# Attention loop with grouped weights and deferred low parts, and the first norm's low parts of one half on GpSimd

## What was changed

In VectorE's program the loop over the tiles is written out in a new order: the shared weights are made for groups of 2, 2, 3 and 1 tiles by one operation each, and the low parts g_lo come later, the last of them inside the first norm. TensorE's program splits `upper_rows` in its high and its low matmul and takes the low ones later. In the first norm the two low parts of the first half move from VectorE to GpSimd, between its two low parts of the gate weights.

```diff
 def split_gates():                                   # GpSimd
     pool.wait_ge(gate_step, 3)
     pool.tensor_tensor(gate_lo[:, W4:W5 + 1, :], gate_sum[:], gate_hi[:, W4:W5 + 1, :].bitcast(F32),
                        ALU.subtract)
-    pool.wait_ge(hN_lo_ready[0], 2)
+    pool.wait_ge(x1_first_ready[0], 2)
+    pool.wait_ge(hN_hi_ready[0], 2)
+    first_low(0)                                     # hN_lo[0] = x1 - hN_hi[0], 2 tiles
+    pool.wait_ge(x1_ready[0], QT)
+    pool.wait_ge(first_hN_hi_ready[0], QT)
+    first_low(1)
     pool.tensor_tensor(gate_lo[:, U3:U5 + 1, :], gate_in[:, 6:8, :],
                        gate_hi[:, U3:U5 + 1, :].bitcast(F32), ALU.subtract).then_inc(gates_ready, 1)
...
-def shared_weight(t):                                # VectorE
-    dve.wait_ge(rtotal_ready, t + 1)
-    dve.tensor_scalar(weight[:, t:t + 1], prob[:, t, H:H + 1], rtotal[:, t:t + 1], None, ALU.mult)\
-       .then_inc(weight_ready, 1)
+def shared_weights(first, count):
+    c = slice(first, first + count)
+    dve.wait_ge(rtotal_ready, first + count)
+    dve.tensor_tensor(weight[:, c], prob[:, c, H], rtotal[:, c], ALU.mult).then_inc(weight_ready, count)
...
-for t in range(NT + 2): logits(t), totals(t - 1), mark_empty(t // 2) if odd, invert(t - 1),
-    own_column(t + 1), extras(t + 1), scale_last_h() at t == NT, shared_weight(t - 1), weigh_low(t - 2)
+own_column(0) logits(0) extras(0) own_column(1) logits(1) totals(0) extras(1) invert(0) mark_empty(0)
+own_column(2) extras(2) logits(2) totals(1) invert(1) own_column(3) shared_weights(0, 2) logits(3)
+extras(3) totals(2) mark_empty(1) weigh_low(0) invert(2) own_column(4) extras(4) logits(4) totals(3)
+weigh_low(1) own_column(5) invert(3) extras(5) logits(5) totals(4) shared_weights(2, 2) own_column(6)
+invert(4) weigh_low(2) logits(6) totals(5) own_column(7) invert(5) extras(6) logits(7) totals(6)
+mark_empty(2) invert(6) extras(7) weigh_low(3) shared_weights(4, 3) totals(7) mark_empty(3) invert(7)
+weigh_low(4) scale_last_h() weigh_low(5) weigh_low(6) shared_weights(7, 1)
...
 first_statistics(0, 0)                               # VectorE, first_norm(0)
 first_aggregate(0, 0)
 first_statistics(0, 1)
+weigh_low(7)
 copy_all_empty()
...
-first_low(u, 0)                                      # for both halves, before statistics(1, 0)
+first_low(0), first_low(1)                           # VectorE: of the second half alone
...
-for t in range(NT):                                  # TensorE
-    if 1 <= t < NT - 2:
-        upper_rows(t - 1)                            # high and low matmul, one after the other
-    lower_rows(t)
-    if t > 0:
-        without_neighbours(t - 1)
-without_neighbours(NT - 1)
-for t in range(NT - 3, NT):
-    upper_rows(t)
+lower_rows(0) upper_rows_high(0) without_neighbours(0) lower_rows(1) upper_rows_low(0)
+upper_rows_high(1) lower_rows(2) without_neighbours(1) upper_rows_low(1) without_neighbours(2)
+upper_rows_high(2) lower_rows(3) upper_rows_high(3) without_neighbours(3) lower_rows(4)
+upper_rows_high(4) upper_rows_low(2) lower_rows(5) without_neighbours(4) upper_rows_high(5)
+lower_rows(6) without_neighbours(5) lower_rows(7) without_neighbours(6) upper_rows_low(3)
+upper_rows_low(4) without_neighbours(7) upper_rows_high(6) upper_rows_high(7) upper_rows_low(5)
+upper_rows_low(6) upper_rows_low(7)
```

## The program it belongs to

```python
h = x @ others_weight
u1, u2 = h @ a1, h @ a2                      # a1, a2: the halves of att_weight
e = u1[:, idx1] + u2[:, idx2]                # pairs (2m, 2m+1) of the flat index, first n // 2 rows differ
e = jnp.where(e >= 0, e, 0.1 * e)
att = jax.nn.softmax(jnp.where(adj > 0, e, -9e15), axis=1)
x = _layernorm(x + att @ h + x @ self_weight)

for _ in range(5):                           # h starts as x
    m_in = m_out = adj @ h
    av = concat(m_in, m_out)
    u3 = h @ u3_w.T + u3_b
    z = sigmoid(av @ w3_w.T + w3_b + u3)
    r = sigmoid(av @ w4_w.T + w4_b + u3)
    hv = tanh(av @ w5_w.T + w5_b + (r * h @ u5_w.T + u5_b))
    h = (1.0 - z) * h + z * hv
x = _layernorm(x + h)
```

## Where the time went without the edit

| | before |
|---|---|
| time, median of 3 runs | 118.35 us (118.22 to 118.82) |
| the profiled execution's own time | 119.03 us |
| its span, slowest core (core 3) | 117.2 us |
| spans of the other cores | 115.3 to 116.6 us |
| mean granted TensorE clock, core 3 | 0.990 of full speed |
| busy: PE, PEld | 109.1 us (93%), 87.0 us (74%) |
| busy: DVE, ACT, POOL | 70.3, 65.6, 50.8 us |
| share of PE in the chain that ended last | 74% |

### Its profile

The page is one execution under the profiler, slowest core; times in us unless marked ns, Lnnn a source line. Parts: engine busy times, 40 slices in busy tenths (PEclk is TensorE's granted clock), DMA queues, the critical chain, the costliest instruction groups (busy, mean ns, idle before and its releaser), DMA issues.

```text
span 117.2 us, 1729 instructions; the slowest of 8 cores (115.3 to 117.2 us)
## 1 busy us (share of the span) xinstructions
PE 109.1 (93%) x546; PEld 87.0 (74%) x546; DVE 70.3 (60%) x225; ACT 65.6 (56%) x143; POOL 50.8 (43%) x77
## 2 busy tenths in 40 slices
PE   6999989999999999999999999999999999999900
PEld 6968649799777877787877878778878788785800
DVE  0100889998993379722888525786157962247980
ACT  4012999764865886523777226783247842464980
POOL 3011477757644640880216910439404099536000
PEclk9999999999999999999999999999999999999995
DMA  1979999970000000000000000000000000000005
GB/s 27 174 248 313 363 335 403 400 288 32 0 3 6 0 0 0 0 0 0 0 3 0 6 0 0 0 0 0 0 0 0 6 0 0 0 0 0 0 0 179
DMA packets 3608, 8.16 MB, mean 70 GB/s; under 512 B 528, under 2 KB 1168, under 8 KB 3600
## 3 DMA queue, kind: packets, MB, share of 16 engines
q1 hardware_dynamic: 3456, 8.00, 20.6%
q10 hardware_dynamic: 144, 0.07, 0.2%
HBM read 5.44 MB, written 0.52 MB: 51 GB/s over the span
## 4 chain that ended last, share of the span: by engine, by line
PE 74%; ACT 8%; DMA 8%; DVE 5%; SPq 1%; issue 1%; DVEq 0%; ACTq 0%
PE bank L985 32%; DMA adj_in<-adj_turned 8%; PE bank L998 6%; PE bank L995 6%; PE bank L994 6%; PE bank L939 4%; PE bank L1055 4%; PE bank L959 3%; ACT adjT L431 3%; PE bank L1006 2%; PE bank L1004 2%; PE bank L1013 2%; ACT prob L441 2%; PE bank L1043 2%; PE bank L1039 2%; PE bank L1038 2%
## 5 line engine op out<-in xcount | busy, mean ns | idle before, releaser
L985 PE MATMUL bank<-adjT,hN_hi 128*128 128x512 f32 x80 | 23.7, 395 | 0.0
L985 PE MATMUL bank<-adjT,hN_lo 128*128 128x512 f32 x80 | 23.0, 400 | 0.0
L384 POOL TENSOR_TENSOR adj_in<-adj_in,hT 128x512 f32<-128x512 f32 x6 | 7.8, 1294 | 27.0 <-ACT adj_in L514 27.0
L985 PEld LDWEIGHTS bank<-adjT,hN_hi 128*128 128x128 f32 x80 | 15.0, 188 | 3.2
L985 PEld LDWEIGHTS bank<-adjT,hN_lo 128*128 128x128 f32 x80 | 14.6, 188 | 3.3 <-DVE hN_lo L706 0.3
L748 DVE TENSOR_TENSOR m_lo<-bank,m_hi 128x512 fp32r<-128x512 f32 x10 | 6.9, 689 | 11.7 <-ACT m_hi L500 11.7
L500 ACT ACTIVATE m_hi<-bank 128x512 fp32r<-128x512 f32 x10 | 6.0, 599 | 13.1 <-PE bank L985 13.1
L994 PE MATMUL bank<-m_hi,gate_hi 128*128 128x512 f32 x29 | 12.6, 433 | 0.0
L998 PE MATMUL bank<-m_lo,gate_hi 128*128 128x512 f32 x29 | 11.6, 400 | 0.0
L995 PE MATMUL bank<-m_hi,gate_lo 128*128 128x512 f32 x29 | 11.4, 394 | 0.0
L379 POOL TENSOR_TENSOR hT_lo<-hT,hT_hi 128x512 fp32r<-128x512 f32 x8 | 10.3, 1291 | 0.7
(11 more groups left out here) (141 smaller groups left out, 226.7 us busy)
## 6 DMA issues: line engine op xcount, KB each, us to landing
adj_in<-adj_turned SPq DMA_DIRECT2D x8, 512.0 KB, 11.1
adjT<-adj_in SPq DMA_DIRECT2D x8, 256.0 KB, 7.6
xT<-x_turned SPq DMA_DIRECT2D x1, 512.0 KB, 6.0
gate_in<-gate_w SPq DMA_DIRECT2D x1, 512.0 KB, 7.3
out<-adj_in SPq DMA_DIRECT2D x1, 256.0 KB, 2.2
head_in<-head SPq DMA_DIRECT2D x1, 128.0 KB, 6.1
out<-adj_in SPq DMA_DIRECT2D x1, 128.0 KB, 1.8
head_in<-head SPq DMA_DIRECT2D x1, 65.0 KB, 2.0
```

What stands on the lines that cost most here:

```text
L384: pool.tensor_tensor(rest[u], rest[u], before(n)[u][:], ALU.mult).then_inc(rest_ready[u], 1)
L985: i = pe.matmul(bM[o][:], part[k][:, q, :], adjT[:, k * HT + q, cols(o)], start=(first and part is parts[0] and q == 0), stop=(last and pa ...
```

## A guess before measuring

The chain of waits was taken to follow TensorE, not full but stopping for VectorE's g_lo; 0.8 us from the loop and 0.2 us from the first norm gave 118.35 - 1.0 = 117.3 us, range 116.5 to 118.1.

## Timing with the edit

Change in run time: -0.71%.

| | before | changed |
|---|---|---|
| median of 10 runs | 118.25 us | 117.56 us |
| ratio to before, 95% interval | | 0.9929 [0.9905, 0.9953] |
| span of the profiled execution, slowest core | 117.2 us (core 3) | 115.9 us (core 1) |
| mean span of the 8 cores | 116.1 us | 115.2 us |
| busy PE, PEld, DVE | 109.1, 87.0, 70.3 us | 108.3, 87.4, 69.5 us |

The account below looks back on a forecast made before the run.

Parts of the forecast that it names:

- Work taken from ahead of the logits makes hs earlier.: Attention loop, VectorE: three low parts and five weight operations fewer ahead of logits(7), up to 2.1 us, estimated 1.5 us.
- The sum for the loop, 0.8 us: Attention loop: TensorE can only get back its stops for g_lo, some 0.8 us of 1.3 us.
- The early stop that was to stay at about 0.5 us: Early attention loop: one TensorE stop of about 0.5 us stays, as the first low part is made after logits(3).
- Fewer weight operations: Attention loop, VectorE: four of eight weight operations go, five fewer ahead of logits(7), counted at 0.21 us each.
- The first norm, 0.2 us: First norm: VectorE, freed of 0.8 us, reaches the second half sooner, where TensorE waited 0.33 us for hN_lo; gain 0.2 us.
- The seventh low part inside the norm: Between the first norm's statistics and inversion: costs 0.34 us, about covered by extra low matmuls behind the last rows.
- The recurrent steps keep the gain.: Behind the first norm: the recurrent steps fill TensorE, so the gain of 1.0 us is kept.
- The way to the other side: Loop and norm: late low parts (0.5 us each for two tiles) and GpSimd's pair (0.3 us) stop TensorE; 118.6 us.

## Review

### Why the prediction was right, and where its reasons were not

**The time.** Forecast was a gain of 1.0 us, 117.3 us in a range of 116.5 to 118.1 us. The medians went from 118.25 to 117.56 us, the ratio is 0.9929 [0.9905, 0.9953], and the gain by it is 0.84 us (0.56 to 1.1 us by the interval). Direction, size and range held.

**The main cause.** TensorE hardly stops any more in the attention loop for the low parts g_lo, which VectorE makes, and it doesn't stop for GpSimd's hs instead, because VectorE is through with the logits sooner. Mean over the cores, the waits of its weight loads for g_lo fell from 0.99 to 0.14 us, those for hs stayed (0.36 and 0.39 us, nearly all at the first tile), and the stretch from the first hs weights to the first adjacency weights fell from 14.31 to 13.82 us. It takes both engines' orders: with TensorE's order alone changed the ratio was 1.0031 [0.9992, 1.0069] (the stops moved to hs, 1.71 us; VectorE took 7.1 us from the fourth logits to the last as before, against 5.9 us in the changed kernel), and with TensorE's old order put back into the changed kernel it was 1.017 [1.0124, 1.0216].

**"Work taken from ahead of the logits makes hs earlier."** Right, but counted wrongly and incomplete. The prediction took five weight operations and three low parts away from ahead of the last logits, up to 2.1 us, an estimated 1.5 us. The two programs give four and two: six weight operations and five low parts stood there before, two and three after. That is 4 x 0.21 + 2 x 0.34 = 1.5 us at most. VectorE took 1.2 us less from the fourth logits to the last, 5.9 us in place of 7.1 us, and the same 5.9 us with eight single weight operations. The forecast didn't suffer, because the loop's term was taken from TensorE's stops and not from this sum.

What was missing is the place of a low part. With the low parts as late as in the change, VectorE's loop otherwise in its old order, and TensorE's new order and the new norm, the kernel was no faster (1.0011 [0.9986, 1.0036]). Low part 0 stood behind four small operations, one of which waits for the next adjacency tile's degree, and TensorE's waits for low parts were 1.21 us, the mean of the cores. On two cores VectorE stood still at that wait for 0.57 and 1.09 us; on the other six only 0.13 to 0.14 us, and TensorE still stopped for 0.77 to 0.89 us. When low parts 0 and 1 were moved ahead of the four, and nothing else, the ratio was 0.9941 [0.9908, 0.9973], beside 0.9936 for the full change on the same chip. Not only the number of operations counts, but which of them stand ahead of what TensorE needs next. The operations and the wait weren't tried apart.

**The sum for the loop, 0.8 us.** It was mis-sized: the stretch gave 0.49 us, or about 0.65 us when the idle time just ahead of the first adjacency weights (mean 0.2 us, on six cores) is counted to the norm. With the loop alone changed it gave 0.62 us. The 1.3 us of stops were those of the slowest core, the mean is 0.99 us. The early stop that was to stay at about 0.5 us was 0.24 us on the slowest core, and waits for the degrees of late adjacency tiles took the place of some stops (mean 0.51 us, before 0.28 us).

**Fewer weight operations.** Counted in the sum, and worth nothing measurable: with eight single ones in the changed kernel the ratio was 0.9931 [0.9901, 0.996]. The last grouped one even took 1.00 us in place of 0.20 us beside GpSimd on six of eight cores.

**The first norm, 0.2 us.** Right in direction and, alone, in size: with only this part changed the stretch from the first adjacency to the first gate weights went from 7.49 to 7.31 us, TensorE's waits for hN_lo (0.33 us) and hT_lo (0.2 us) went, and GpSimd's 0.73 us per low part were hidden, as forecast. The prediction gave it to VectorE's freed time alone. Part of it may be that VectorE's first low part no longer runs beside GpSimd's split of the gate weights: with TensorE's loop order alone changed, that low part took 0.42 us in place of 0.52 us, and the same stretch was 7.36 us with nothing of the norm changed. In time the norm's 0.998 [0.9944, 1.0016] isn't clear by itself. In the full change the stretch fell by 0.35 us, and what goes beyond 0.2 us is where the line is drawn. On two cores it was 7.30 us. On the six others the late weight operation of 1.00 us held up the statistics, TensorE idled 0.14 to 0.36 us just ahead of its first adjacency weights and 0.17 us behind them, and with the idle time ahead the stretch was 7.36 us. The norm's share is then about 0.15 us and the loop's about 0.65 us.

**The seventh low part inside the norm** was said to be about covered by the extra low matmuls. The traces bear this out. The low part of the eighth tile lies there on all cores of the changed kernel, and on the two cores where the weight operation took 0.14 us, and on all eight with single weight operations, the stretch was 7.3 us with no wait for VectorE's hN_hi, as with the norm alone changed. The 0.16 us that TensorE's weights waited for hN_hi on the slowest core go with the weight operation of 1.00 us. The low part wasn't tried apart from the rest.

**"The recurrent steps keep the gain."** Right: from the first gate weights to the end the mean is 80.08 us before and 80.04 us after.

**The way to the other side** (late low parts stopping TensorE, 118.6 us) did not come about in the change. The run with VectorE's old order and only the low parts later shows that it was near: 1.21 us of waits for g_lo, and no gain.

### What to carry to other kernels

On an in-order engine, ask of each postponed operation not only what it makes room for, but which operations and which wait it now stands behind, and when its reader wants it: with two low parts ahead of the next tile's small operations and its wait the kernel ran at 0.994 of the time before, with both behind them at 1.001. A stop of TensorE that names one producer may hide a second producer with the same pace; here, with the consumer alone reordered, the stop only changed its name. Fewer operations aren't a gain if the grouped one reads two SBUF tensors while GpSimd is at work.

### What the runs showed of the hardware

A VectorE operation with two inputs in SBUF stood still for as long as GpSimd's two-input operation ran. The product of 128x1 that starts at 25.89 us, 0.01 us behind GpSimd's sum, ends at 26.89 us; GpSimd ends at 26.87 us. The low part of 128x256 beside GpSimd's 1.01 us took 1.24 us, not 0.41 us, and ended 0.27 us after GpSimd. Where the product of 128x1 started 0.01 us ahead of GpSimd's sum it took 0.14 us. VectorE's operation of 128x1 with one tensor and a column as scalar took 0.20 us in the same place. This is what the Trainium skill, "SBUF — State Buffer", section "SBUF: two separate sides", states: VectorE and GpSimd share a port pair, "an exclusive lock, not a bandwidth split", which a VectorE operation with two SBUF inputs needs beside a GpSimd operation that reads SBUF, and which the one that starts first keeps for its whole instruction. The traces agree, in both orders.

The arrival of the adjacency tiles differs between cores and executions by more than the change is worth: with the grouped weights made single again, core 6 of the profiled execution waited 1.8 us for the degree of one tile, and its first gate weights came at 38.6 us, those of the other cores at 34.3 to 35.2 us. Means over the cores showed what the slowest core alone couldn't, but one execution's mean can be off by a few tenths too: the two profiled executions of the changed kernel gave 20.96 and 21.18 us from hs to the gates.
